# Gelu kept in PSUM and the second product in quarters, in the expert stage of a fused network

### What does this kernel compute?

```python
xf = layernorm(h).reshape(-1, 64)
gate = xf @ Wg + bg
top_w, top_i = top_k(gate, 2); top_w = softmax(top_w)
w_dense = sum(one_hot(top_i, 8) * top_w[..., None], axis=1)
out = 0
for e in range(8):
    g = gelu(xf @ W1[e] + b1[e])              # exact gelu, 64 -> 256
    out += w_dense[:, e:e+1] * (g @ W2[e] + b2[e])   # 256 -> 64
return h + out
```

### Which lines change?

Gelu is written back into the PSUM bank of z, and the high and low parts read it there; the f32 buffer in SBUF goes away. The z products get six banks (five in turn and the sixth once in a quad) and run four chunks ahead; the second product gets two banks, each holding a quarter of a quad (two experts, all four token tiles). VectorE makes 5 of the 16 high parts as before, in other chunks. It weighs a quarter with one instruction of 512, four in a quad, and GpSimd adds quarter to quarter, then the two experts, then the residual, and the four tiles are written out in one transfer.

```diff
-SPARE = 4
-DVE_HIGH = [0, 4, 7, 9, 13]
+ZBANK = [0, 1, 2, 3, 4, 0, 1, 2, 3, 4, 5, 0, 1, 2, 3, 4]
+SPARE = 6
+BACK = [min(d for d in range(1, CHUNKS + 1) if ZBANK[e - d] == ZBANK[e]) for e in range(CHUNKS)]
+DVE_HIGH = [0, 3, 7, 11, 14]
 ACT_HIGH = [e for e in range(CHUNKS) if e not in DVE_HIGH]
+PART = 4
+PARTS = CHUNKS // PART
...
+        def gbuf(e):
+            return slice(ZBANK[e] * QTOK, (ZBANK[e] + 1) * QTOK)
...
-            with pool.Fori(0, QUADS) as j:
-                for pair in range(2):
-                    yc = ycomb[:, pair * 2 * E * D:(pair + 1) * 2 * E * D].rearrange("p (t e) -> p t e", t=2)
-                    total = osum[:, pair * 2 * D:(pair + 1) * 2 * D]
-                    pool.wait_ge(d_dve, 8 * j + 6 + 2 * pair)
-                    left = E * D
-                    for step in range(3):
-                        left //= 2
-                        dst = total.rearrange("p (t d) -> p t d", t=2) if step == 2 else yc[:, :, 0:left]
-                        ins = pool.tensor_tensor(dst, yc[:, :, 0:left], yc[:, :, left:2 * left], ALU.add)
-                        if step < 2:
-                            ins.then_inc(d_pool, 1)
-                            pool.wait_ge(d_pool, 4 * j + 2 * pair + step + 1)
-                        else:
-                            ins.then_inc(y_summed, 1)
-                            pool.wait_ge(y_summed, 2 * j + pair + 3)
-                    pool.wait_ge(o_out[pair], 16 * j + 16)
-                    pool.tensor_tensor(ofin[:, pair * 2 * D:(pair + 1) * 2 * D], total,
-                                       h2all[:, bass.ds((j * QUAD + 2 * pair) * D, 2 * D)], ALU.add).then_inc(o_done, 1)
+
+            def part(k):
+                return ycomb[:, k * QTOK:(k + 1) * QTOK]
+
+            def add_part(j, k):
+                pool.wait_ge(d_dve, 2 + j * PARTS + k + 1)
+                if k > 1:
+                    pool.wait_ge(d_pool, PARTS + j * PARTS + k - 1)
+                pool.tensor_tensor(part(0), part(0), part(k), ALU.add).then_inc(d_pool, 1)
+
+            def finish(j):
+                pool.wait_ge(d_pool, PARTS + j * PARTS + PARTS - 1)
+                pool.wait_ge(o_out, 16 * j + 16)
+                pairs = part(0).rearrange("p (t e d) -> p t e d", t=QUAD, e=2)
+                total = ofin.rearrange("p (t d) -> p t d", t=QUAD)
+                pool.tensor_tensor(total, pairs[:, :, 0, :], pairs[:, :, 1, :], ALU.add).then_inc(d_pool, 1)
+                pool.wait_ge(d_pool, PARTS + j * PARTS + PARTS)
+                pool.tensor_tensor(ofin, ofin, h2all[:, bass.ds(j * QUAD * D, QUAD * D)], ALU.add).then_inc(o_done, 1)
+
+            def body(j, behind):
+                if behind:
+                    add_part(j - 1, 3)
+                    finish(j - 1)
+                add_part(j, 1)
+                add_part(j, 2)
+
+            body(0, behind=False)
+            with pool.Fori(1, QUADS) as j:
+                body(j, behind=True)
+            add_part(QUADS - 1, 3)
+            finish(QUADS - 1)
...
-            buf = lambda e: slice(e % SPARE * QTOK, (e % SPARE + 1) * QTOK)
-
-            def gelu_of(n, e):
-                act.wait_ge(z_done, n + 1)
-                act.wait_ge(g_lo, n + 1)
-                act.activation(gelu[:, buf(e)], bank[e % SPARE][:, :], ACT.Gelu, scale=cols["isz"],
-                               bias=eb1[:, e:e + 1]).then_inc(z_act, 1)
-
-            def gelu_high(n, e):
-                act.wait_ge(z_act, SPARE + n + 1)
-                act.wait_ge(y_prod, n + 1)
-                act.activation(ghi[:, buf(e)], gelu[:, buf(e)], ACT.Copy, scale=cols["sg"]).then_inc(g_hi, 1)
+
+            def gelu_of(j, e):
+                act.wait_ge(z_done, j * CHUNKS + e + 1)
+                z = bank[ZBANK[e]][:, :]
+                act.activation(z, z, ACT.Gelu, scale=cols["isz"], bias=eb1[:, e:e + 1]).then_inc(z_act, 1)
+
+            def gelu_high(j, e):
+                act.wait_ge(z_act, j * CHUNKS + e + 1)
+                act.wait_ge(y_prod, CHUNKS + j * CHUNKS + e - BACK[e] + 1)
+                act.activation(ghi[:, gbuf(e)], bank[ZBANK[e]][:, :], ACT.Copy, scale=cols["sg"]).then_inc(g_hi, 1)
 
             with act.Fori(0, QUADS) as j:
                 for e in range(CHUNKS):
-                    gelu_of(j * CHUNKS + e, e)
-                    if e > 0 and e - 1 not in DVE_HIGH:
-                        gelu_high(j * CHUNKS + e - 1, e - 1)
-                gelu_high(j * CHUNKS + CHUNKS - 1, CHUNKS - 1)
+                    gelu_of(j, e)
+                    if e - 1 in ACT_HIGH:
+                        gelu_high(j, e - 1)
+                gelu_high(j, CHUNKS - 1)
...
-            buf = lambda e: slice(e % SPARE * QTOK, (e % SPARE + 1) * QTOK)
-
             def gelu_low(j, e):
-                n = j * CHUNKS + e
-                v.wait_ge(y_prod, n + 1)
+                z = bank[ZBANK[e]][:, :]
                 if e in DVE_HIGH:
-                    k = j * len(DVE_HIGH) + DVE_HIGH.index(e) + 1
-                    v.wait_ge(z_act, SPARE + n + 1)
-                    v.tensor_scalar(ghi[:, buf(e)], gelu[:, buf(e)], c["sg"], None, ALU.mult).then_inc(g_dvehi, 1)
-                    v.wait_ge(g_dvehi, k)
+                    n = j * CHUNKS + e
+                    v.wait_ge(y_prod, CHUNKS + n - BACK[e] + 1)
+                    v.wait_ge(z_act, n + 1)
+                    v.tensor_scalar(ghi[:, gbuf(e)], z, c["sg"], None, ALU.mult).then_inc(g_dvehi, 1)
+                    v.wait_ge(g_dvehi, j * len(DVE_HIGH) + DVE_HIGH.index(e) + 1)
                 else:
                     v.wait_ge(g_hi, j * len(ACT_HIGH) + ACT_HIGH.index(e) + 1)
-                v.scalar_tensor_tensor(glo[:, buf(e)], gelu[:, buf(e)], c["sg"], ghi[:, buf(e)],
-                                       ALU.mult, ALU.subtract).then_inc(g_lo, 1)
-
-            WEIGHS = 8
-
-            def weigh(j, half, pair, k):
-
-                if pair == 0:
-                    v.wait_ge(y_prod, SPARE + j * CHUNKS + (half + 1) * CHUNKS // 2)
-                v.wait_ge(y_summed, 2 * j + pair + 1)
-                for t in range(2):
-                    tile_no = 2 * pair + t
-                    dst = ycomb[:, tile_no * E * D + half * E // 2 * D:tile_no * E * D + (half + 1) * E // 2 * D]
-                    src = bank[4 + 2 * half + pair][:, t * E // 2 * D:(t + 1) * E // 2 * D]
-                    w = wds[:, bass.ds((j * QUAD + tile_no) * E + half * E // 2, E // 2)]
-                    v.tensor_tensor(dst.rearrange("p (e d) -> p e d", e=E // 2),
-                                    src.rearrange("p (e d) -> p e d", e=E // 2),
-                                    w.unsqueeze(2).broadcast_to([P, E // 2, D]), ALU.mult).then_inc(d_dve, 1)
-                v.wait_ge(d_dve, j * WEIGHS + 2 * k + 2)
-                if pair == 1:
-                    v.sem_inc(y_used, 1)
+                v.scalar_tensor_tensor(glo[:, gbuf(e)], z, c["sg"], ghi[:, gbuf(e)], ALU.mult, ALU.subtract)\
+                 .then_inc(g_lo, 1)
+
+            def weigh(j, k):
+
+                v.wait_ge(y_prod, CHUNKS + j * CHUNKS + (k + 1) * PART)
+                v.wait_ge(d_pool, j * PARTS + (k if k > 0 else PARTS))
+                dst = ycomb[:, k * QTOK:(k + 1) * QTOK].rearrange("p (t e d) -> p t e d", t=QUAD, e=2)
+                src = bank[6 + k % 2][:, :].rearrange("p (t e d) -> p t e d", t=QUAD, e=2)
+                w = wds[:, bass.ds(j * QUAD * E, QUAD * E)].rearrange("p (t e) -> p t e", e=E)[:, :, 2 * k:2 * k + 2]
+                v.tensor_tensor(dst, src, w.unsqueeze(3).broadcast_to([P, QUAD, 2, D]), ALU.mult).then_inc(d_dve, 1)
 
             def body(j, behind):
                 for e in range(CHUNKS):
                     gelu_low(j, e)
-                    if behind and e in (2, 3):
-                        weigh(j - 1, 1, e - 2, e)
-                    if e in (10, 11):
-                        weigh(j, 0, e - 10, e - 10)
+                    if behind and e == 1:
+                        weigh(j - 1, PARTS - 1)
+                    if e in (5, 9, 13):
+                        weigh(j, e // PART - 1)
 
             body(0, behind=False)
             with v.Fori(1, QUADS) as j:
                 body(j, behind=True)
-            weigh(QUADS - 1, 1, 0, 2)
-            weigh(QUADS - 1, 1, 1, 3)
+            weigh(QUADS - 1, PARTS - 1)
...
             def z_product(j, e):
 
-                pe.wait_ge(z_act, j * CHUNKS + e + 1)
                 for w in (w1hi, w1lo):
-                    mm = pe.matmul(bank[e % SPARE][:, :], w[:, e * P:(e + 1) * P], xn2t[:, bass.ds(j * QTOK, QTOK)],
+                    mm = pe.matmul(bank[ZBANK[e]][:, :], w[:, e * P:(e + 1) * P], xn2t[:, bass.ds(j * QTOK, QTOK)],
                                    start=(w is w1hi), stop=(w is w1lo))
                 mm.then_inc(z_done, 1)
 
             def y_product(j, e):
 
-
-                pe.wait_ge(g_lo, SPARE + j * CHUNKS + e + 1)
-                half, expert = e // E, e // 2 % (E // 2)
```

(38 more changed lines are left out.)

### Where does the old version spend its time?

The page is one execution under the profiler, slowest core; times in us unless marked ns, Lnnn a source line. Parts: engine busy times, 40 slices in busy tenths (PEclk is TensorE's granted clock), DMA queues, the critical chain, the costliest instruction groups (busy, mean ns, idle before and its releaser), DMA issues.

```text
span 2999.7 us, 98993 instructions
## 1 busy us (share of the span) xinstructions
PE 2768.9 (92%) x29427; PEld 2230.8 (74%) x29427; DVE 2725.8 (91%) x5408; ACT 2544.5 (85%) x6077; POOL 1960.2 (65%) x2216
## 2 busy tenths in 40 slices
PE   0999999999999999999999999999999698777776
PEld 0888888888888888888888888888888577533333
DVE  6999999999999999999999999999999756478887
ACT  0999999999999999999999999999999321187886
POOL 0778887887888788878887888887888300023223
PEclk9999999999999999999999999999999655588888
DMA  6000000000000000000000000000000000000000
GB/s 136 11 10 10 10 10 10 10 10 10 10 10 10 10 10 10 10 10 10 10 10 10 10 10 10 10 10 10 10 10 10 2 0 0 0 4 6 6 5 7
DMA packets 149710, 34.61 MB, mean 12 GB/s; under 512 B 147982, under 2 KB 148494, under 8 KB 148814
## 3 DMA queue, kind: packets, MB, share of 16 engines
q1 hardware_dynamic: 149692, 34.40, 6.1%
HBM read 9.94 MB, written 2.10 MB: 4 GB/s over the span
## 4 chain that ended last, share of the span: by engine, by line
PE 81%; issue 10%; POOL 4%; DVE 3%; DMA 1%; SPq 1%; POOLq 0%; ACT 0%; DVEq 0%; ACTq 0%
PE bank L1059 38%; PE bank L1075 27%; PE bank L1047 10%; POOL xs L478 3%; PE bank L1041 1%; DMA xs<-in_x 1%; PE bank L1165 1%; PE bank L1153 1%; PE bank L1148 1%; PE bank L1158 1%; DVE xs L862 1%; PE bank L1204 1%; PE bank L1144 1%; SPq L365 0%; DVE xs L865 0%
## 5 line engine op out<-in xcount | busy, mean ns | idle before, releaser
L418 POOL TENSOR_TENSOR ptlo<-pt,pthi 128x375 f16<-128x375 f32 x1640 | 1458.7, 900 | 475.1 <-ACT pthi L504 475.0
L1059 PE MATMUL bank<-ablklo,h0hi 125*128 125x150 f16 (+1 forms) x4920 | 1168.9, 238 | 0.0
L1059 PE MATMUL bank<-ablkhi,h0hi 125*128 125x150 f16 (+1 forms) x4920 | 1132.3, 241 | 0.9 <-DVE h0lo L740 0.9
L1059 PE MATMUL bank<-ablkhi,h0lo 125*128 125x150 f16 (+1 forms) x4920 | 1128.5, 239 | 0.0
L740 DVE SCALAR_TENSOR_TENSOR h0lo<-bank,h0hi 125x384 f16<-125x384 f32 x1640 | 906.9, 553 | 68.0 <-ACT h0hi L499 13.5
L504 ACT ACTIVATE pt<-bank 128x375 f32<-128x375 f32 x1640 | 801.7, 489 | 75.7 <-PE bank L1059 3.5
L499 ACT ACTIVATE h0hi<-bank 125x384 f16<-125x384 f32 x1640 | 827.6, 505 | 7.3 <-PE bank L1047 7.3
L504 ACT ACTIVATE pthi<-bank 128x375 f16<-128x375 f32 x1640 | 798.9, 487 | 0.0
L753 DVE SCALAR_TENSOR_TENSOR q<-bank,col,abar 128x375 f32<-128x375 f32 x1230 | 739.4, 601 | 1.1 <-PE bank L1075 0.9
L1047 PEld LDWEIGHTS bank<-w0b,yt 72*128 72x128 f16 x4920 | 400.2, 100 | 230.1 <-DMA yt<-ylo 70.8
L764 DVE TENSOR_REDUCE hbar<-q 128x750 f32 (+1 forms) x615 | 568.4, 924 | 0.2
(11 more groups left out here) (198 smaller groups left out, 2672.1 us busy)
## 6 DMA issues: line engine op xcount, KB each, us to landing
yt<-yhi SPq DMA_DIRECT2D x820, 8.8 KB
yt<-ylo SPq DMA_DIRECT2D x820, 8.8 KB
xs<-in_x SPq DMA_DIRECT2D x10, 720.7 KB, 21.0
xcur<-xs SPq DMA_DIRECT2D x205, 35.2 KB, 2.2
out<-xs SPq DMA_DIRECT2D x32, 64.0 KB, 1.7
ew<-in_ew SPq DMA_DIRECT2D x3, 512.0 KB
bn1row<-in_bn1t SPq DMA_DIRECT2D x1, 320.0 KB, 3.5
bn2row<-in_bn2t SPq DMA_DIRECT2D x1, 160.0 KB, 4.8
```

Source lines behind the costliest of these rows:

```text
L418: pool.tensor_tensor(ptlo[:, s % PBUF, :], pt[:, s % PBUF, :], pthi[:, s % PBUF, :], ALU.subtract)\
L1059: mm = pe.matmul(bank[2 + s % 2][:, c0:c0 + width], h[:, s % HBUF, b * C:(b + 1) * C], a[0:BLOCK, ABASE[b]:ABASE[b] + width], start=first, ...
```

### How fast was the old version?

| | |
|---|---|
| median time | 3001.51 us |
| the profiled execution: time, span | 3001.53 us, 2999.7 us |
| mean granted TensorE clock | 0.937 |
| span busy: TensorE, VectorE, ScalarE, GpSimd | 92%, 91%, 85%, 65% |
| chain that ended last: TensorE, issue, GpSimd, VectorE | 81%, 10%, 4%, 3% |

### What was expected?

ScalarE was taken as the floor at 19.6 us a quad, the stage at 20.5: 2.2 us less, 35 us over 16 quads. With about 3 us at the end, 3001.5 - 38 gives about 2963 us, range 2938 to 2987.

### Faster or slower?

Change in run time: -2.7%.

The kernel takes 2919.03 us (median of four runs, 2918.43 to 2920.31) against 3001.18 us before: a ratio of 0.9727, 95% interval 0.971 to 0.9744. That is 82 us less, outside the predicted range of 2938 to 2987 us on the fast side. The profiled execution took 2919.32 us, its span is 2917.1 us.

The account below looks back on a forecast made before the run.

Parts of the forecast that it names:

- ScalarE as a floor of 19.6 us a quad: Expert stage: ScalarE's 16 gelus at 0.76 us and 11 high parts at 0.68 set the floor, 19.6 us a quad.
- VectorE's smaller load: Expert stage: VectorE's work was to fall from 19.9 to 18.1 us a quad, below ScalarE's 19.6.
- 0.9 us above ScalarE's floor: Expert stage: expected pace of 20.5 us a quad against ScalarE's need of 19.6.
- 18.1 us a quad: VectorE in the expert stage: 16 low parts at 0.74 us, 5 high parts at 0.70 and 4 weighings at 0.69.
- The end: Tail after the last weighing: loses one pair's sums and one output transfer, about 3 us.
- disturbed less: VectorE's low parts: from 909 ns on average to about 740, since GpSimd adds less beside them.
- The deeper ring and single weighings: Expert stage: five chunks under way instead of four and weighings one at a time cut stalls, some 2.7 us a quad before.
- The feared slowing by in-place gelu and PSUM reads: Expert stage: z banks held longer, slower gelu and PSUM reads give 23.3 us a quad, about 3008 us; chance of slower 0.06.

### Why was the prediction wrong, and where it was right?

**The main cause.** Keeping gelu in PSUM freed VectorE from GpSimd. Before, a low part (the f16 remainder of a chunk, 512 columns) took 0.69 us alone and 1.25 us while GpSimd added, 909 ns on average; with gelu in PSUM it takes 746 ns. Single low parts took 743 to 1754 ns before (2640 to 2990 us) and 739 to 752 ns after (2640 to 2900 us): none is stretched any more. With gelu put back into SBUF and all else as after the change, the kernel took 2955.4 us instead of 2919.0, 36 us more, and VectorE had 37 us more work; there VectorE was 98% busy and ScalarE 90%, so VectorE set the pace. Cutting GpSimd's first adds to a few columns, which leaves out most of the adding up of the experts, was worth 36 us in the kernel before (2965.4 us) and 0.9 us, within the spread of the runs, in the kernel after (2918.1 us). The second cause is the ring: with the z product three chunks ahead instead of four the kernel took 2944.0 us, 25 us more. With both undone it took 2989.1 us; the remaining 12.5 us against before (10 to 20 by the interval) belong to the quarters, the spread weighings, the fewer adds and the shorter end, which were not tried one by one, except that the trace shows about 3.5 us of them at the end.

**Why GpSimd stopped mattering.** The low part read two operands from SBUF, gelu and the high part; now it reads one from PSUM. The high part on VectorE, made in its quick form from SBUF, took 0.48 us when it started ahead of an add and 1.50 us behind one; from PSUM every one between 2640 and 2900 us took 739 to 745 ns. The Trainium skill, page SBUF — State Buffer, section "SBUF: two separate sides", says that VectorE and GpSimd share a pair of SBUF ports, which a VectorE instruction needs if it has two SBUF inputs or runs in a two-port mode, and that the one that comes second waits for the other to end. The trace agrees: a high part started 0.52 us into an add that took 1.73 us, and ended 0.29 us after it. Two low parts that followed the start of an add took 2.29 us with gelu in SBUF and 1.41 us with gelu in PSUM.

**The step that failed: ScalarE as a floor of 19.6 us a quad.** The prediction multiplied the mean durations of ScalarE's instructions by their count, let the stage settle 0.9 us above that, at 20.5 us a quad, and so counted VectorE's smaller load as worth nothing. The stage ran at 17.7. After the change the busy times of ScalarE's two rows add up to 195.5 + 128.0 = 323.5 us, more than the 284.0 us that the stage takes, because ScalarE's instructions overlap. The pace is the distance from start to start. ScalarE before:

```profile
2800.06 0.71 ACT L594 ACTIVATE xs<-xs,col 128x512 f16<-128x512 f32 x1
2800.68 0.77 ACT L588 ACTIVATE xs<-bank,eb,col 128x512 f32<-128x512 f32 x1
2801.34 0.71 ACT L594 ACTIVATE xs<-xs,col 128x512 f16<-128x512 f32 x1
2801.95 0.77 ACT L588 ACTIVATE xs<-bank,eb,col 128x512 f32<-128x512 f32 x1
```

ScalarE after:

```profile
2760.38 0.73 ACT L604 ACTIVATE xs<-bank,col 128x512 f16<-128x512 f32 x1
2760.95 0.80 ACT L599 ACTIVATE bank<-bank,eb,col 128x512 f32<-128x512 f32 x1
2761.61 0.74 ACT L604 ACTIVATE xs<-bank,col 128x512 f16<-128x512 f32 x1
2762.18 0.82 ACT L599 ACTIVATE bank<-bank,eb,col 128x512 f32<-128x512 f32 x1
```

Before, a gelu holds ScalarE for 0.66 us and a high part for 0.62, so 16 x 0.66 + 11 x 0.62 = 17.4 us a quad could be read before the change, not 20.0; after, 16 x 0.66 + 11 x 0.57 = 16.8 us. The floor was put 2.8 us a quad too high, 45 us over 16 quads, which is about the distance from 2963 us to the result. The Trainium skill, page ScalarE: Activation LUTs, section "What ACT_TABLE_LOAD costs", says that back-to-back activations overlap by about 93 ns. The trace before agrees (0.71 - 0.62 and 0.77 - 0.66 us); after the change the overlap is larger, 0.14 to 0.17 us.

VectorE after, in a stretch without waits:

```profile
2755.39 0.74 DVE L1007 SCALAR_TENSOR_TENSOR xs<-bank,col,xs 128x512 f16<-128x512 f32 x1
2756.04 0.74 DVE L1003 TENSOR_SCALAR xs<-bank,col 128x512 f16<-128x512 f32 x1
2756.82 2.07 DVE L1007 SCALAR_TENSOR_TENSOR xs<-bank,col,xs 128x512 f16<-128x512 f32 x3
2758.80 0.68 DVE L1017 TENSOR_TENSOR xs<-bank,xs 128x512 f32<-128x512 f32 x1
2759.40 0.74 DVE L1007 SCALAR_TENSOR_TENSOR xs<-bank,col,xs 128x512 f16<-128x512 f32 x1
```

From start to start a low part holds VectorE for 0.66 us (three in 1.98), a high part for 0.78 and a weighing for 0.60, so 16 x 0.66 + 5 x 0.78 + 4 x 0.60 = 16.9 us a quad, as much as ScalarE needs. The prediction's 0.9 us above ScalarE's floor is therefore right in size only: it is not shown that ScalarE, or VectorE, sets the pace alone after the change. VectorE stands idle for 11.5 us before its low parts, mostly for ScalarE, and ScalarE for 5.8 us before its gelus, mostly for TensorE.

**What was right.** VectorE's instructions were put at 18.1 us a quad by their durations, and their rows give 285.9 / 16 = 17.9 us, with 700 ns expected for the high part (741 measured), 740 for the low part (746) and 690 for the weighing (680). The end was to lose 3 us and lost 3.5.

**Right in direction, wrong in reason or size.** The low part was expected to be disturbed less because GpSimd adds less; with the fewer adds but gelu in SBUF it still took 855 ns, against 909 before and 746 from PSUM, so that reason covers at most a third of the fall. The deeper ring and single weighings were called the real gain; the depth is worth 25 us with gelu in PSUM, less than PSUM itself. The feared slowing by in-place gelu and PSUM reads did not come: gelu from start to start stayed at 0.66 us, and ScalarE's high part fell from 0.62 to 0.57.

**Still open.** The granted TensorE clock rose from 0.88 to 1.00 between 2800 and 2900 us, while TensorE went from 74 to 81 us busy in these 100. What that gives by itself was not tried. With three chunks ahead it was 1.00 as well between 2640 and 2900 us, so the 25 us of depth are not the clock's. With gelu in SBUF again it was 0.97 there, and with the short adds in the kernel before it rose from 0.88 to 0.97; how much of each 36 us the clock gives is not shown, but VectorE's work alone changed by 37 and 35 us.

### What carries over to other kernels?

Where VectorE sets the pace and GpSimd works beside it, look at one VectorE instruction with and without a GpSimd instruction in the same moment; if it is stretched, try letting it read one operand from PSUM. Here that paid although the high part lost its quick form. Take the pace of every engine from the distance between starts in the timeline, not from mean durations times count, before calling one the floor. A deeper ring is priced by the waits that it takes away: one more chunk under way took 17 us off VectorE's idle time before the low parts here (28.4 to 11.5), and 25 us off the kernel.

### What did the runs show that was not expected?

ScalarE's mean durations were longer where its instructions follow each other more closely: gelu 792 and high part 727 ns after the change, 753 and 685 ns with three chunks ahead, where ScalarE waits more; nothing of the instructions differs. Their growth cost no time, since the starts stayed 0.66 and 0.57 us apart in both kernels where nothing was waited for.

The hold-up by GpSimd goes both ways: an add of 512 columns took 1263 ns with gelu in PSUM and 1604 ns with gelu in SBUF.
